# Layers 0 and 1 of a graph network: the node rows x turned by VectorE and moved inside SBUF instead of turned by TensorE

## The edit

The rows of x now go to the ring of 8 blocks that a later stage also uses. VectorE turns each block in squares of 32x32, four blocks before its product, and writes them with a step of 8 elements (x_turned holds two blocks of a pair interleaved); four transfers a pair move the squares to p_xT, which TensorE loads as weights with that step. TensorE's four transposes a block and ScalarE's copy out of PSUM go. The transfers of p_x1T are merged too, 4 a pair in place of 16; partition 4k+c then holds feature 32c+k, and the weights lin and w0 are loaded once more in that row order. The hardware loop of the stage covers 8 blocks in place of 4, and p_xx has two buffers in place of four.

```diff
     for a in range(4):
-        for c in range(4):
-            sp.dma_start(across[32 * c:32 * (c + 1), a], turned[32 * a:32 * (a + 1), c]).then_inc(sem, DMA)
+        sp.dma_start(across[:, a], turned[32 * a:32 * (a + 1)]).then_inc(sem, DMA)
+
+
+def rows_as_swapped(weights):
+
+    return weights.rearrange("(c k) o -> k c o", c=4)
...
             first = dict(
-                x=eb("p_x", [P, 4, G, H]), xs=eb("p_xs", [P, 2, G, H]), xd=eb("p_xd", [P, 2, G, H]),
+                xs=eb("p_xs", [P, 2, G, H]), xd=eb("p_xd", [P, 2, G, H]),
                 sdeg_part=eb("sdeg_part", [P, 3, EB * G], BF16),
-                d_mv=eb("d_mv", [P, 3, 2]), d_rs=eb("d_rs", [P, 1]), row=eb("row", [P, H]),
+                d_mv=eb("d_mv", [P, 3, 2]), d_rs=eb("d_rs", [P, 1]), row=eb("row", [P, H]), lin=eb("lin_swapped", [P, H]), w0=eb("w0_swapped", [P, H]),
                 part=eb("bias_part", [3, H], BF16), rest=eb("bias_rest", [3, 2, H]))
-            arrivals = {m: [nc.alloc_semaphore(name=f"nodes01_{m}{i}") for i in range(2)]
-                        for m in ("x_in", "xs_in", "xd_in", "pen_in")}
+            arrivals = {m: [nc.alloc_semaphore(name=f"nodes01_{m}{i}") for i in range(n)]
+                        for m, n in (("x_in", 4), ("xs_in", 2), ("xd_in", 2), ("pen_in", 2))}
...
         loads += [(s["cols"][:, c:c + 1], col(a[n])) for c, n in col_loads]
+        loads += [(first["lin"][:, :], rows_as_swapped(a["lin_T"])),
+                  (first["w0"][:, :], rows_as_swapped(a["L0_gnn_W"][0:P, :]))]
...
-        x, xs, xd, pen = first["x"], first["xs"], first["xd"], first["pen"]
+        x, xs, xd, pen = ring["rows"], first["xs"], first["xd"], first["pen"]
         v, o = sb("p_v", [P, 4, G, H]), sb("p_o", [P, 4, G, H])
-        xT, xx = sb("p_xT", [P, 2, BLK]), sb("p_xx", [P, 4, BLK])
+        xx = sb("p_xx", [P, 2, BLK])
+        x_turned, xT = sb("p_xt", [P, 2, 4, 32, 2, G]), sb("p_xT", [P, 2, 4, 32, 2, G])
...
         STEPS = NB + 10
-        UNROLL, FIRST, LATE = 4, 16, 6
+        UNROLL, FIRST, LOOP_TO, LATE = 8, 16, NB // 8 * 8, 6
+        X_AHEAD = 4
...
             for t in range(0, NB + 12, 2):
-                m = t // 2
-                if 4 <= t < NB:
+                m = t // 2 + 2
+                if live(m, NB // 2):
                     after(sp, summed, t - 2)
-                    sp.dma_start(x[:, slots(t)].rearrange("p h j f -> p h (j f)"), x_v[m]).then_inc(x_in[m % 2], DMA)
+                    sp.dma_start(x[:, m % 4 * 2:m % 4 * 2 + 2].rearrange("p h j f -> p h (j f)"),
+                                 x_v[m]).then_inc(x_in[m % 4], DMA)
...
                     swap_groups(sp, x1T[:, q % 2], o_turned[:, q % 2], x1_in[q % 2])
+                if live(t, NB):
+                    q = t // 2
+                    sp.wait_ge(x_squared, t + 2)
+                    after(sp, product, t - 2)
+                    swap_groups(sp, xT[:, q % 2], x_turned[:, q % 2], xT_in[q % 2])
...
                 pool.wait_ge(e_saved[q], DMA * (EB // 2))
+            pool.wait_ge(summed, NB)
         def _(pe):
-            def bank_t_left(t):
-
-                e = t.back(1).pair().back(BEHIND)
-                if t.slot % 2 == 1 and e.live(EB):
-                    pe.wait_ge(xd_copied, e.b + 1)
-                elif t.back(1).live(NB):
-                    pe.wait_ge(x_copied, t.b)
-
                 even = t.slot % 2 == 0
-                if t.live(NB):
-                    pe.wait_ge(x_in[t.pair().of(2)], landed(2, t.pair()))
-                    bank_t_left(t)
-                    transpose4(nc, bank_t, x[:, t.of(4)], s["ident"]).then_inc(x_turned, 1)
...
                     pe.wait_ge(active, n.b + 1)
-                    nc.tensor.matmul(flat(bank_l), s["R1"][:, :], xx[:, n.of(4), :],
+                    nc.tensor.matmul(flat(bank_l), s["R1"][:, :], xx[:, n.of(2), :],
                     after(pe, h2_ready, n.b)
-                    nc.tensor.matmul(flat(bank_u), s["R2"][:, :], xx[:, n.of(4), :],
+                    nc.tensor.matmul(flat(bank_u), s["R2"][:, :], xx[:, n.of(2), :],
                 if t.live(NB):
-                    pe.wait_ge(x_copied, t.b + 1)
+                    q = t.pair()
+                    pe.wait_ge(xT_in[q.of(2)], landed(2, q, 4))
                     for j in range(G):
-                        i = nc.tensor.matmul(bank_o[:, j, :], xT[:, t.of(2), tile(j)], s["w0"][:, 0, :],
+                        i = nc.tensor.matmul(bank_o[:, j, :], xT[:, q.of(2), :, :, t.slot % 2, j].rearrange("p a i -> p (a i)"), first["w0"][:, :],
...
                     q = n.pair()
-                    pe.wait_ge(x1_in[q.of(2)], landed(2, q, 16))
+                    pe.wait_ge(x1_in[q.of(2)], landed(2, q, 4))
                     after(pe, h1_ready, n.b)
-                    nc.tensor.matmul(flat(bank_l), s["lin"][:, :], by_column(x1T[:, q.of(2), :, n.slot % 2]),
+                    nc.tensor.matmul(flat(bank_l), first["lin"][:, :], by_column(x1T[:, q.of(2), :, n.slot % 2]),
                                      start=True, stop=True).then_inc(lined, 1)
-            staggered(pe, FIRST, NB, STEPS, UNROLL, step)
+            staggered(pe, FIRST, LOOP_TO, STEPS, UNROLL, step)
...
                 even = t.slot % 2 == 0
-                if t.live(NB):
-                    act.wait_ge(x_turned, t.b + 1)
-                    after(act, product, t.b - 1)
-                    nc.scalar.activation(xT[:, t.of(2), :], flat(bank_t), ACT.Copy).then_inc(x_copied, 1)
...
+            def turn_x(n):
+                q = n.pair()
+                dve.wait_ge(x_in[q.of(4)], landed(4, q))
+                if n.past(4):
+                    dve.wait_ge(xT_in[q.of(2)], landed(2, q.back(2), 4))
+                turn_squares(nc, x_turned[:, q.of(2), :, :, n.slot % 2, :].rearrange("p c i j -> p c j i"),
+                             x[:, n.of(8)]).then_inc(x_squared, 1)
+
...
                     if n.past(4):
-                        dve.wait_ge(x1_in[q.of(2)], landed(2, q.back(2), 16))
+                        dve.wait_ge(x1_in[q.of(2)], landed(2, q.back(2), 4))
                     turn_squares(nc, o_turned[:, q.of(2), :, n.slot % 2].rearrange("p c (j i) -> p c j i", j=G),
                                  o[:, n.of(4)]).then_inc(o_squared, 1)
+                n = t.back(-X_AHEAD)
+                if n.live(NB):
+                    turn_x(n)
                 n = t.back(8)
...
                     dve.wait_ge(biased, n.b + 1)
-                    dve.wait_ge(x_in[q.of(2)], landed(2, q))
-                    nc.vector.scalar_tensor_tensor(v[:, n.of(4)], v[:, n.of(4)], 0.0, x[:, n.of(4)],
+                    nc.vector.scalar_tensor_tensor(v[:, n.of(4)], v[:, n.of(4)], 0.0, x[:, n.of(8)],
...
                                                    ALU.is_lt, ALU.mult)
-            staggered(dve, FIRST, NB, STEPS, UNROLL, step_and_more)
+            for b in range(X_AHEAD):
+                turn_x(Turn(0, b, UNROLL))
+            staggered(dve, FIRST, LOOP_TO, STEPS, UNROLL, step_and_more)
```

More of the change, by code:

```diff
@@ L426, in _ @@
             for t in range(2):
-                sp.dma_start(first["x"][:, 2 * t:2 * t + 2].rearrange("p h j f -> p h (j f)"),
+                sp.dma_start(ring["rows"][:, 2 * t:2 * t + 2].rearrange("p h j f -> p h (j f)"),
                              pair_rows_of(a["x"])[t]).then_inc(arrivals["x_in"][t], DMA)
@@ L597, in nodes01 @@
         o_squared, x1_in = sem("o_squared"), [sem(f"x1_in{i}") for i in range(2)]
-        (x_turned, x_copied, product, biased, summed, counted, guarded, rooted, scaled,
+        x_squared, xT_in = sem("x_squared"), [sem(f"xT_in{i}") for i in range(2)]
+        (product, biased, summed, counted, guarded, rooted, scaled,
          applied, lined, active, u_done1, u_done2, h1_ready, h2_ready, cat_done, r0_ready) = (sem(m) for m in (
-             "x_turned", "x_copied", "product", "biased", "summed", "counted",
+             "product", "biased", "summed", "counted",
              "guarded", "rooted", "scaled", "applied", "lined", "active", "u_done1", "u_done2", "h1_ready", "h2_ready",
@@ L659, in _ @@
                 if t == NB + 2:
+                    sp.wait_ge(summed, NB)
                     for b in range(4):
@@ L822, in step @@
                     pe.wait_ge(xd_in[e.of(2)], landed(2, e, G))
-                    after(pe, x_copied, t.b + 1, NB)
-                    if t.fixed and t.b >= NB:
-                        pe.wait_ge(xd_copied, e.b)
+                    after(pe, xd_copied, e.b)
                     transpose4(nc, bank_t, xd[:, e.of(2)], s["ident"]).then_inc(xd_turned, 1)
@@ L895, in step @@
                     act.wait_ge(lined, n.b + 1)
-                    after(act, r0_ready, n.b - 3)
-                    nc.scalar.activation(xx[:, n.of(4), :], flat(bank_l), ACT.Silu, bias=col(LIN_B)).then_inc(active, 1)
-            staggered(act, FIRST, NB, STEPS, UNROLL, step)
+                    after(act, r0_ready, n.b - 1)
```

(4 more changed lines are left out.)

## The program it belongs to

```python
def _L0_gnn_ref(x, W, b, src, dst):
    diff = x[dst] - x[src]
    max_diff = jax.ops.segment_max(diff, dst, num_segments=x.shape[0])
    max_diff = jnp.where(jnp.isneginf(max_diff), 0, max_diff)
    h = jnp.concatenate([x, max_diff], axis=1)
    return jax.nn.relu(h @ W + b)
...
# layer 1, for a node without incoming edges (agg1 = agg2 = 0)
x = swish(x @ lin_W.T + lin_b)
h1 = swish((agg1 @ conv1_rel_W.T + conv1_rel_b + x @ conv1_root_W.T) @ lin1_W.T + lin1_b)
h2 = swish((agg2 @ conv2_rel_W.T + conv2_rel_b + x @ conv2_root_W.T) @ lin2_W.T + lin2_b)
h = jnp.concatenate([h1, h2], axis=1) @ cat_W.T + cat_b + x
for i in range(3):
    h = swish(h @ lins_W[i].T + lins_b[i]) + h
...
x = layernorm(x + L0(x));  x = layernorm(x + L1(x));  ...
```

## Where the time went without the edit

| | us |
|---|---|
| median of 3 runs | 5493.06 (5492.36 to 5501.74) |
| profiled execution, time | 5499.39 |
| profiled execution, span | 5497.7 |
| TensorE busy over the span | 4493.2 (82%) |
| VectorE busy | 4277.1 (78%) |
| GpSimd busy | 4082.7 (74%) |
| ScalarE busy | 3611.4 (66%) |

### One profiled run, no edit

The page is one execution under the profiler, slowest core; times in us unless marked ns, Lnnn a source line. Parts: engine busy times, 40 slices in busy tenths (PEclk is TensorE's granted clock), DMA queues, the critical chain, the costliest instruction groups (busy, mean ns, idle before and its releaser), DMA issues. The chain is left out here.

```text
span 5497.7 us, 86744 instructions
## 1 busy us (share of the span) xinstructions
PE 4493.2 (82%) x19734; PEld 2745.4 (50%) x19734; DVE 4277.1 (78%) x8462; ACT 3611.4 (66%) x8833; POOL 4082.7 (74%) x4125
## 2 busy tenths in 40 slices
PE   7999999999999989999999999999677756661000
PEld 4555555555555534444444477777454534441000
DVE  6777777777777748888888899999788854447776
ACT  4677777777777744444444488888688854446665
POOL 6777777777777768777777377777777767777777
PEclk9999999999999999999999999999755555665555
DMA  5677777777777737666656599999799867775443
GB/s 139 157 173 172 170 171 168 172 168 173 174 168 172 174 86 209 177 177 179 179 175 178 182 362 364 363 363 366 272 288 284 281 206 226 235 228 159 135 136 103
DMA packets 633782, 1136.09 MB, mean 207 GB/s; under 512 B 156270, under 2 KB 300328, under 8 KB 633542
## 3 DMA queue, kind: packets, MB, share of 16 engines
q1 hardware_dynamic: 528182, 982.77, 58.5%
q0 software_dynamic: 100352, 149.23, 11.8%
q10 hardware_dynamic: 5008, 1.60, 0.1%
HBM read 648.47 MB, written 438.76 MB: 198 GB/s over the span
## 5 line engine op out<-in xcount | busy, mean ns | idle before, releaser
L846 ACT ACTIVATE p_s<-p_ps,cols 128x512 f32<-128x512 f32 x588 | 403.9, 687 | 331.3 <-PE p_ps L798 207.2
L1180 POOL DMA_INDIRECT ring_rows<-t_rows,home_cols x384 | 440.8, 1148 | 119.3 <-issue 88.6
L711 POOL DMA_INDIRECT p_xs<-in_x,src_cols x388 | 375.1, 967 | 194.4 <-issue 99.4
L718 POOL DMA_INDIRECT home<-edge_row_cols,scatter_cols x392 | 427.7, 1091 | 119.2 <-issue 119.2
L187 POOL DMA_INDIRECT u_rows<-t_rows,home_cols x392 | 391.4, 998 | 145.6 <-issue 117.6
L194 POOL DMA_INDIRECT out<-u_res,scatter_cols x392 | 407.0, 1038 | 121.8 <-issue 117.8
L187 POOL DMA_INDIRECT ring_rows<-t_rows,home_cols x400 | 397.1, 993 | 126.3 <-issue 116.1
L711 POOL DMA_INDIRECT p_xd<-in_x,dst_cols x388 | 400.1, 1031 | 107.5 <-issue 107.5
L1189 POOL DMA_INDIRECT home_cols<-home,src_cols x376 | 380.5, 1012 | 111.4 <-issue 86.0
L1276 ACT ACTIVATE q_s<-q_ps,cols 128x512 f32<-128x512 f32 x294 | 202.0, 687 | 359.3 <-PE q_ps L1253 304.5
L218 DVE BATCH_NORM_STATS2 r_counts<-r_v 128x6 f32<-128x256 f32 x980 | 373.5, 422 | 10.1
(11 more groups left out here) (308 smaller groups left out, 14277.3 us busy)
## 6 DMA issues: line engine op xcount, KB each, us to landing
p_x<-in_x SPq DMA_DIRECT2D x98, 512.0 KB
t_rows<-p_o SPq DMA_DIRECT2D x98, 512.0 KB
p_x1T<-p_oT SPq DMA_DIRECT2D x1568, 32.0 KB
hT<-ring_own SPq DMA_DIRECT2D x98, 512.0 KB
q_hn<-hT SPq DMA_DIRECT2D x98, 512.0 KB
r_h<-hT SPq DMA_DIRECT2D x98, 512.0 KB
r_x<-t_rows SPq DMA_DIRECT2D x98, 512.0 KB
t_rows<-r_y SPq DMA_DIRECT2D x98, 512.0 KB
```

The costliest lines, as they stand in the source:

```text
L711: nc.gpsimd.indirect_dma_start(out=rows[:, j, :], out_offset=None, in_=a["x"], in_offset=bass.IndirectOffsetOnAxis(ap=idx[:, j:j + 1], axi ...
L718: nc.gpsimd.indirect_dma_start(out=tab["home"], out_offset=bass.IndirectOffsetOnAxis(ap=s["scat"][:, k:k + 1], axis=0), in_=s["at"][:, k:k ...
L846: nc.scalar.activation(act_out[i][:, :], flat(bank_r), ACT.Silu, bias=col(LS0 + i)).then_inc(r_act[i], 1)
L1180: nc.gpsimd.indirect_dma_start(out=rows[:, e % 4, j, :], out_offset=None, in_=tab["t1"], in_offset=bass.IndirectOffsetOnAxis(ap=s["home"][ ...
```

## Measured

Change in run time: +4.2%.

The changed kernel takes 5731.16 us (median of 8 runs, 5709.78 to 5751.1) against 5499.75 us of the kernel before in the same session: a ratio of 1.0422, 95% interval 1.0399 to 1.0445, so 231 us slower. The forecast was 5485 us, with a range of 5445 to 5560.

A forecast was written before the change was run, and what follows sets the result against it. TensorE, with no idle time in this stage, was taken as the bound. Transposes giving 0 to 20 us, a few us lost filling the stage and a few regained by the loop made about 8 us faster: 5485 us, range 5445 to 5560.

The forecast's parts named there:

- the way to slower: TensorE's strided p_xT loads in layer 0's product: if twice as long, up to 0.43 us a block, 5570 us; slower 0.30.
- about 8 us faster: Whole kernel: 0 to 20 us from the transposes, a few us lost filling the stage, a few regained by the loop.
- still fits, mostly in its waits for products: VectorE's turn, before the first residual sum: 0.70 us a block more, busy time from 305 to about 334 us of 400.
- a wait for ScalarE's p_xx: Before the product with R1: nearly all 86 us of saved transposes return as waiting, leaving 0 to 20 us gained.
- the second set of moves inside SBUF: Transfers of x to p_xT: 0.5 MB a pair added, to about 3.3 MB, with 8 issues in place of 16.

## Review

### Why the prediction was wrong

The forecast was 5485 us, slightly faster; the kernel became 231 us slower (5731.16 against 5499.75, ratio 1.0422).

**The main cause: TensorE's weight loads with a step of 32 bytes.** A load of 128 float32 columns took 331 ns in place of 192, and the eight loads and products of a block took 1.77 us in place of 0.89 from an engine that had no idle time. With this load put into the kernel before, and no transfer or VectorE turn of x added, the time grew by 172 us (1.0303). With contiguous loads in the changed kernel, the ratio fell from 1.042 to 1.013, 160 us. The Trainium skill says in "Advanced Engine Details and Errata", section SBUF Cachelines, that the lines are of 16 bytes, that at least two hits on a line are needed to absorb the latency, and that another line per access costs; these traces agree, with 192 ns for contiguous float32 and 331 ns with a step of 32 bytes.

**The step that failed: "If the strided loads take twice as long, a block grows by up to 0.43 us, 84 us in all" stood as the way to slower, while the sum of "about 8 us faster" had nothing for the load.** The prediction named the mechanism and left it outside the sum. Both parts were off. The loads were slow in every block, and the size was 0.88 us a block (172 / 196), not 0.43: the estimate split the 1.05 us of a block evenly between loads and products, as if only the load would stretch. In the records both grew, the loads from 192 to 331 ns and the products behind them from 275 to about 400 ns, so the whole stretch of loads and products doubled and not half of it.

**The second failed step: VectorE takes on 0.70 us a block, which "still fits, mostly in its waits for products".** Written with a step of 32 bytes, the turn took 1085 ns, against 704 ns for the same turn written in runs. With contiguous writes alone the changed kernel took 1.0322 in place of 1.0422, 55 us less.

**What the prediction did not see: when the transfers land.** It counted their bytes and issues, and not how long before the product they are sent. They were sent behind some 2 MB of stores and other moves and only 7.6 to 8.9 us before the product that needs them. TensorE waited for them up to 2.6 us at a time, and VectorE, which must wait for them before it turns another block, up to 3.4 us. TensorE came to this product 0.32 us a block later on average. With the transfers sent right after the load of x, 27 us before their product, 107 us came back (1.0228), though the queue ahead of them was no shorter. After some of its waits TensorE also ran at 1.2 GHz in place of 2.4 for a few us, 15 times in 1550 us, which cost about 0.12 us a block, some 23 us of the 231. In the kernel before, and with the transfers sent early, the clock was full in the same stretch. The costs overlap, and each hides in part behind another's wait: taken away one at a time they give back 160, 55 and 107 us, 322 us in sum, while taking away all three at once gave 0.048 of the ratio (1.042 to 0.994), about 265 us.

**What was right, and how far.** Most of the saved transposes (0.44 us a block, 86 us in all) was expected to come back as a wait for ScalarE's p_xx, and over half of it did: the stretch from the product with lin to the product with R1 was 2.24 us before and 2.05 us after on average, and with both strides and the late landings removed the kernel took 5461.29 us, 31 us faster than before (0.994). That run leaves out the right order of the elements, so it is a measurement and not a kernel to use. The mechanism was right and its size was not: the forecast of this part was 0 to 0.1 us a block, 0 to 20 us, and the runs gave back 0.18 us a block, 35 us. The prediction worked it out from one seam of 2.16 us, where the mean was 2.24 us. It was also right that the bandwidth of the second set of moves inside SBUF does no harm: in that run the DMA engines were busy 0.85, and no engine waited for p_xT.

### What to carry to other kernels

A layout that makes a transfer cheap can make every reader and writer of it slow: before data is interleaved, look at the step in bytes with which each engine then goes through it, and price a strided operand as a cost in the sum, not as a risk beside it. A transfer on which an engine's next step depends is sent as early as its buffers allow (here 27 us ahead in place of 8, with the same work in the queue before it), and a wait placed ahead of unrelated work in an engine's program order delays that work too. And a piece taken off a fully busy engine is worth only what the chain through the other engines leaves at that spot.

### What the runs showed of the hardware that was not expected

- Loading 128x128 float32 weights with a step of 32 bytes took 331 to 335 ns against 192 ns contiguous, and the product that followed was recorded at about 400 ns against 275; the pace of eight pairs went from about 0.9 to 1.8 us a block.
- VectorE's turn in squares of 32x32, 128x512 float32, took 1085 ns when written with a step of 32 bytes and 688 to 704 ns when written in runs.
- Four transfers of 128 KB inside SBUF took the issue queue 2.5 to 4.3 us, where 16 transfers of 32 KB took about 11 us for the same bytes.
- TensorE's granted clock fell from 2.4 to 1.2 GHz for a few us after some of the waits for p_xT, 15 times in 1550 us of the changed kernel (mean 0.98). With the transfers sent early, and in the kernel before with the strided load alone, TensorE did not wait for them and the clock was 1.00 in the same stretch.
